# Layer-0 experts: combine weights spread for two pairs on different array rows, low halves and down high halves moved between engines

### What is the reference?

```python
def _L0_ffn_ref(hidden_states, router_w, expert_bias, w_gate, w_down, w_gate_shared, w_down_shared):
    ...
    x = hidden_states.reshape(-1, H)
    logits = x @ router_w.T + expert_bias[None, :]
    probs = jax.nn.sigmoid(logits)
    top_w, top_idx = jax.lax.top_k(probs, TOP_K)
    top_w = top_w / (jnp.sum(top_w, axis=-1, keepdims=True) + 1e-09)
    top_w = top_w * ROUTED_SCALE
    combine = combine.at[jnp.arange(T)[:, None], top_idx].set(top_w)
    h1 = jax.nn.silu(jnp.einsum('th,eih->eti', x, w_gate))
    h1w = h1 * combine.T[:, :, None]
    routed = jnp.einsum('eti,ehi->th', h1w, w_down)
    shared = jax.nn.silu(x @ w_gate_shared.T) @ w_down_shared.T
    return (routed + shared).reshape(B, S, H)
```

### What was edited?

The combine weights, in three bf16 parts, are laid out in groups of 32 rows (3 x 10 used, the rest zero), so that the combine of a pair contracts over 32 rows instead of 120, and that of the next pair over other 32 rows. Two combines are issued together every second step, into four PSUM banks instead of three. All low halves of the activations go to VectorE; the high halves of the down weights go from ScalarE to GpSimd. GpSimd clears the padded array at the stage's start, and the selection matrix is smaller and built with more operations.

```diff
-        self.select0 = sb(ctx, "f0_select", [120, 20, P], BF16)
+        self.select0 = sb(ctx, "f0_select", [P, 5, P], BF16)
...
-    YB, HB, CB, TB = 0, (1, 2, 3), (4, 5, 6), 7
+    YB, HB, CB, TB = 0, (1, 2, 3), (4, 5, 6, 7), 7
...
-        parts = sb("parts", [P, NT, GROUPS, 3, GE], BF16)
+        parts = sb("parts", [P, NT, GROUPS * 4, 32], BF16)
...
                 def down_low(b):
+                    pool.wait_ge(s[f"down_in{b % WR}"], 16 * (b // WR + 1))
+                    if b >= WR:
+
+                        pool.wait_ge(s["y_units"], (b - WR + 1) * PER_BLOCK)
+                    pool.tensor_copy(dh[b % WR][:], raw_d[b % WR][:]).then_inc(s["dh_out"], 1)
                     pool.wait_ge(s["dh_out"], b + 1)
                     pool.tensor_tensor(dl[b % WR][:], raw_d[b % WR][:], dh[b % WR][:].bitcast(F32), ALU.subtract).then_inc(s["dl_out"], 1)
 
-                def low(w):
-                    pool.wait_ge(s["hh_done"], w + 1)
-                    pool.tensor_tensor(hl[w % R][:], hid[w % R][:], hh[w % R][:].bitcast(F32), ALU.subtract).then_inc(s["hl_odd"], 1)
-
+                pool.memset(parts[:].rearrange("p t q c -> p (t q c)"), 0.0).then_inc(s["parts_zero"], 1)
...
-                    pe.matmul(k.bank(CB[w % len(CB)]), k.select0[:, w // PER_BLOCK, :], ct[:, w % PER_BLOCK, :], start=True,
+                    rows = slice(32 * (w % 4), 32 * (w % 4) + 32)
+                    pe.matmul(k.bank(CB[w % len(CB)]), k.select0[rows, w // 16, :], ct[rows, w // 4 % 4, :], start=True,
                               stop=True).then_inc(s["c_done"], 1)
...
-                    if 0 <= w - LEAD < PAIRS:
+                    if 0 <= w - LEAD < PAIRS and (w - LEAD) % 2 == 0:
                         combine(w - LEAD)
+                        combine(w - LEAD + 1)
...
-                    act.activation(flat(dh[b % WR]), flat(raw_d[b % WR]), ACT.Copy).then_inc(s["dh_out"], 1)
...
                 for w in range(LEAD, STEPS):
                     if w - LEAD < PAIRS:
                         weigh(w - LEAD)
-                    if (w - LEAD - 1) % 2 == 0 and 0 <= w - LEAD - 1 < PAIRS:
+                    if 0 <= w - LEAD - 1 < PAIRS:
                         low(w - LEAD - 1)
```

More of the change, by code:

```diff
@@ L304, in later_constants @@
     step(pool.tensor_copy(k.ident_bf[:], k.ident[:]))
-    for select, n, width in ((k.select0[:].rearrange("p j (h c) -> p (j h) c", c=IN0), 40, IN0), (k.select1[:], NE1, P)):
+    for select, n, width, groups in ((k.select0[:].rearrange("p j (h c) -> p (j h) c", c=IN0), 10, IN0, 4), (k.select1[:], NE1, P, 1)):
         step(pool.memset(select, 0.0))
-        for part in range(3):
-            step(pool.affine_select(out=select, in_=select, compare_op=ALU.not_equal, fill=1.0, base=-part * n,
-                                    pattern=[[-1, n], [0, width]], channel_multiplier=1))
+        for group in range(groups):
+            for part in range(3):
+                step(pool.affine_select(out=select, in_=select, compare_op=ALU.not_equal, fill=1.0, base=-32 * group - part * n,
+                                        pattern=[[-1, n], [0, width]], channel_multiplier=1))
     for e in range(NE1):
@@ L1240, in stage_experts_0 @@
     PAIRS = NE0 // 2
-    GE = 40
-    GROUPS = NE0 // GE
-    ROWS = 3 * GE
+    GROUPS, SHARE = 4, 10
     PER_BLOCK = 4
     BLOCKS = PAIRS // PER_BLOCK
-    assert GROUPS == PER_BLOCK and GE == 2 * BLOCKS
+    assert GROUPS * 4 * SHARE == NE0 and 3 * SHARE <= 32
     LEAD, LAG, EARLY = 16, 6, 3
@@ L1260, in stage_experts_0 @@
         shared = sb("shared", [IN0, S])
-        ct = sb("ct", [ROWS, GROUPS, S], BF16)
+        ct = sb("ct", [P, GROUPS, S], BF16)
         lg, prb, rep, comb, rest = (sb(n, [P, NT, NE0]) for n in ("lg", "prb", "rep", "comb", "rest"))
@@ L1274, in stage_experts_0 @@
                  "gate_in0 gate_in1 gate_in2 down_in0 down_in1 down_in2 gh_out gl_out dh_out dl_out "
-                 "h_done c_done act_done hid_done hh_done hl_even hl_odd y_units y_all y_out y_tok")
+                 "h_done c_done act_done hid_done hh_done hl_done parts_zero y_units y_all y_out y_tok")
         s = {n: k.sem("f0_" + n) for n in names.split()}
@@ L1283, in parts_out @@
         def parts_out(t):
-            return ps[0:ROWS, CB[t // 2], :].bitcast(BF16).rearrange("p (t g n) -> p t g n", t=2, n=P)[:, t % 2, :, :]
+            return ps[:, CB[t // 2], :].bitcast(BF16).rearrange("p (t g n) -> p t g n", t=2, n=P)[:, t % 2, :, :]
         def flat(block_of_weights):
@@ L1339, in _ @@
                         down_low(down_block(w))
-                    if (w - LEAD - 1) % 2 and 0 <= w - LEAD - 1 < PAIRS:
-                        low(w - LEAD - 1)
             @block.tensor
@@ L1365, in output @@
                         pe.wait_ge(s["dl_out"], b + 1)
-                    pe.wait_ge(s["hl_odd" if w % 2 else "hl_even"], w // 2 + 1)
+                    pe.wait_ge(s["hl_done"], w + 1)
                     last = split_product(pe, k.bank(YB), (dh[b % WR][:, q, :], dl[b % WR][:, q, :]), (hh[w % R][:], hl[w % R][:]),
@@ L1390, in _ @@
                             for g in range(GROUPS):
-                                last = pe.transpose(parts_out(t)[:, g, :], parts[:, t, g, :, :].rearrange("p a e -> p (a e)"), k.ident_bf[:])
+                                last = pe.transpose(parts_out(t)[:, g, :], parts[:, t, 4 * g:4 * g + 4, :].rearrange("p r c -> p (r c)"), k.ident_bf[:])
                         last.then_inc(s["ptr"], 1)
@@ L1437, in _ @@
                         gate_high(gate_block(w))
[L1438 to L1441, removed]
                     if w == LEAD - EARLY + 1:
@@ L1462, in weigh @@
                     if w >= R:
-                        v.wait_ge(s["hl_odd" if w % 2 else "hl_even"], (w - R) // 2 + 1)
+                        v.wait_ge(s["hl_done"], w - R + 1)
                     v.tensor_tensor(hid[w % R][:], act_h[w % RA][:], k.bank(CB[w % len(CB)]), ALU.mult).then_inc(s["hid_done"], 1)
@@ L1468, in low @@
                     v.wait_ge(s["hh_done"], w + 1)
-                    v.tensor_tensor(hl[w % R][:], hid[w % R][:], hh[w % R][:].bitcast(F32), ALU.subtract).then_inc(s["hl_even"], 1)
+                    v.tensor_tensor(hl[w % R][:], hid[w % R][:], hh[w % R][:].bitcast(F32), ALU.subtract).then_inc(s["hl_done"], 1)
                 layernorm_vector(k, v, k.x)
@@ L1500, in by_block, with by_group @@
                 def by_block(a):
-                    return a.rearrange("p (n g e) -> p g n e", g=GROUPS, e=2)
-                def by_group(a):
-                    return a.rearrange("p g (n e) -> p g n e", e=2)
+                    return a.rearrange("p (n q e) -> p q n e", q=GROUPS * 4, e=2)
+                def by_group(t, part):
+                    return parts[:, t, :, part * SHARE:(part + 1) * SHARE].rearrange("p q (n e) -> p q n e", e=2)
+                v.wait_ge(s["parts_zero"], 1)
                 src = comb
@@ L1508, in _ @@
                     for t in range(NT):
-                        last = v.tensor_copy(by_group(parts[:, t, :, part, :]), by_block(src[:, t, :]))
+                        last = v.tensor_copy(by_group(t, part), by_block(src[:, t, :]))
                     step(last)
@@ L1513, in _ @@
                             last = v.tensor_tensor(by_block(rest[:, t, :]), by_block(src[:, t, :]),
-                                                   by_group(parts[:, t, :, part, :]), ALU.subtract)
+                                                   by_group(t, part), ALU.subtract)
                         step(last)
```

### What does the profiler show before the change?

The page is one execution under the profiler, slowest core; times in us unless marked ns, Lnnn a source line. Parts: engine busy times, 40 slices in busy tenths (PEclk is TensorE's granted clock), DMA queues, the critical chain, the costliest instruction groups (busy, mean ns, idle before and its releaser), DMA issues. The chain is left out here.

```text
span 480.1 us, 6905 instructions; the slowest of 8 cores (470.0 to 480.1 us)
## 1 busy us (share of the span) xinstructions
PE 380.2 (79%) x2124; PEld 271.1 (56%) x2124; DVE 325.1 (68%) x748; ACT 290.5 (61%) x613; POOL 264.5 (55%) x336
## 2 busy tenths in 40 slices
PE   0394778999999947487999999999836677577696
PEld 0273665766666525465677777776524455445685
DVE  5669856777765238667698666667958877264696
ACT  2375656677665115365998888886623778445472
POOL 3599365555544043214599778777851435294063
PEclk9998589999999969868999999999976989979799
DMA  7241000000000000215022222211024000000000
GB/s 167 54 55 31 3 0 1 0 2 1 1 2 1 1 0 0 68 27 172 22 89 87 90 87 87 68 44 45 1 62 201 1 1 2 0 1 1 2 1 11
DMA packets 13160, 17.87 MB, mean 37 GB/s; under 512 B 3580, under 2 KB 7108, under 8 KB 13124
## 3 DMA queue, kind: packets, MB, share of 16 engines
q1 hardware_dynamic: 13124, 17.43, 12.9%
HBM read 17.29 MB, written 0.13 MB: 36 GB/s over the span
## 5 line engine op out<-in xcount | busy, mean ns | idle before, releaser
L1465 DVE TENSOR_TENSOR f_hid<-f_act_h,ps 128x512 f32<-128x512 f32 x80 | 53.5, 684 | 27.9 <-PE ps L1359 19.1
L474 POOL TENSOR_SCALAR a_prob<-a_prob,a_rsum 128x130 f32<-128x130 f32 (+1 forms) x64 | 33.4, 541 | 47.3 <-DVE a_rsum L728 47.3
L1452 ACT ACTIVATE f_act_h<-ps 128x512 f32<-128x512 f32 x80 | 47.4, 602 | 17.9 <-PE ps L250 17.6
L594 ACT ACTIVATE a_prob<-a_sc,a_nmax 128x130 f32<-128x130 f32 (+1 forms) x64 | 35.8, 560 | 32.6 <-DVE a_nmax L717 32.2
L1329 POOL TENSOR_TENSOR f_hl<-f_hid,f_hh 128x512 fp32r<-128x512 f32 x40 | 53.1, 1333 | 3.7 <-ACT f_hh L1424 3.7
L1424 ACT ACTIVATE f_hh<-f_hid 128x512 fp32r<-128x512 f32 x80 | 50.0, 629 | 8.2 <-DVE f_hid L1465 7.9
L248 PE MATMUL ps<-f_hh,f_dh 128*128 128x512 f32 x80 | 45.7, 571 | 0.4 <-POOL f_hl L1329 0.3
L717 DVE CUSTOM_DVE_ANT_0 a_sc<-ps,a_bias 128x130 f32<-128x130 f32 (+1 forms) x64 | 30.0, 491 | 20.5 <-PE ps L250 14.3
L1321 POOL TENSOR_TENSOR f_gl<-f_raw_g,f_gh 128x512 fp32r<-128x512 f32 x20 | 28.1, 1403 | 28.4 <-ACT f_gh L1410 28.4
L1469 DVE TENSOR_TENSOR f_hl<-f_hid,f_hh 128x512 fp32r<-128x512 f32 x40 | 38.9, 972 | 6.5 <-ACT f_hh L1424 5.1
L1602 POOL TENSOR_SCALAR a_prob<-a_prob,a_rsum 128x256 f32<-128x256 f32 (+1 forms) x32 | 18.3, 586 | 30.9 <-DVE a_rsum L1649 30.9
(11 more groups left out here) (363 smaller groups left out, 1099.9 us busy)
## 6 DMA issues: line engine op xcount, KB each, us to landing
f_raw_g<-in_expert_gates SPq DMA_DIRECT2D x20, 256.0 KB, 2.9
f_raw_d<-in_expert_downs SPq DMA_DIRECT2D x20, 256.0 KB, 2.7
f_dense<-in_dense_pairs SPq DMA_DIRECT2D x4, 768.0 KB, 8.5
a_qn<-in_L_attn_w_q SPq DMA_DIRECT2D x1, 512.0 KB, 6.5
a_kn<-in_L_attn_w_kv SPq DMA_DIRECT2D x1, 512.0 KB, 9.1
a_vv<-in_L_attn_w_kv SPq DMA_DIRECT2D x1, 512.0 KB, 10.0
a_vv<-in_L_attn_w_out SPq DMA_DIRECT2D x1, 512.0 KB, 6.1
x_resid<-in_x SPq DMA_DIRECT2D x1, 256.0 KB, 3.6
```

The source lines that it names most:

```text
L474: last = pool.tensor_scalar(prob[:, h % RP, i, 0:keys(i)], prob[:, h % RP, i, 0:keys(i)], rsum[:, h % RP, i:i + 1], 0.0, ALU.mult, ALU.add)
L594: act.activation(prob[:, r, i, 0:keys(i)], sc[i][:], ACT.Exp, scale=-1.0, bias=nmax[:, r, i:i + 1], accum_out=sums[:, r, i:i + 1]).then_in ...
L1452: act.activation(act_h[w % RA][:], k.bank(HB[w % len(HB)]), ACT.Silu).then_inc(s["act_done"], 1)
L1465: v.tensor_tensor(hid[w % R][:], act_h[w % RA][:], k.bank(CB[w % len(CB)]), ALU.mult).then_inc(s["hid_done"], 1)
```

### What were the times without the change?

| | before |
|---|---|
| time, median of three runs | 482.83 us |
| profiled execution, span of the slowest core | 480.1 us |
| TensorE matmul busy | 380.2 us (79%) |
| VectorE busy | 325.1 us (68%) |
| ScalarE busy | 290.5 us (61%) |
| GpSimd busy | 264.5 us (55%) |
| TensorE busy from 250 to 330 us | 20.00 us in each 20 us, granted clock 1.00 |
| ScalarE SiLU (L1452), high half (L1424), block high halves (L1410, L1417) | 602, 629, 625 and 623 ns |
| a one-source operation of 128x512 on GpSimd in a later stage (L1602) | 692 ns |

### What did the forecast say?

VectorE was taken to bound the products' stretch: 110.4 us of work plus 21.6 us of waits for GpSimd, 132 us, 15 us more than before. That gave 497 us, range 482 to 508, with slower at 0.79.

### Faster or slower?

The kernel now needs 0.97% more time.

| | before | after |
|---|---|---|
| time, median of 20 runs | 483.06 us | 488.43 us |
| ratio after / before | | 1.0097, 95% interval 1.0068 to 1.0127 |
| first to last product (VectorE), all eight cores | 116.8 us | 120.9 to 121.0 us |
| last product to the copy of the result (`f_yT`) | 4.7 us | 3.1 us |

The change makes the kernel about 1% slower, some 4.7 us (483.06 x 0.0097). The forecast was 497 us, 14 us more than before. In some executions of any of these kernels the cores of one die are granted a lower clock and the time is longer; the ratios, and the medians given beside them from here on, leave such executions out. For the changed kernel that median is 487.8 us, for the kernel before 483.06 us.

What follows compares the result with a forecast made beforehand.

Steps and rivals of the forecast that it cites:

- TensorE's saving of 9 us lies off the path: Paired part of the layer-0 experts: overlapping combines save TensorE 40 slots, 9 us, but VectorE's work sets the time.
- 6.5 slots: TensorE in the paired part: matmul slots per pair if the two combines overlap fully, 1.50 us instead of 1.62.
- VectorE at 1.38 us a pair, as the new limit: Paired part: VectorE does every product (0.686 us) and subtraction (0.693 us), so 80 pairs need at least 110.4 us.
- the forecast 132 us: Stretch of the 80 products: 110.4 us of VectorE work plus 21.6 us of waits, 15 us more than before.
- exclusion between VectorE's and GpSimd's subtractions: Paired part: about 36 GpSimd subtractions each hold a VectorE subtraction back by about 0.6 us, 21.6 us in all.
- the ends: Both ends of the products' stretch: most of the loss, VectorE's 1.38 us a pair replacing TensorE's 0.92 us.
- The clearing of the padded array: Stage's start: GpSimd's clearing of the weight parts fits in its wait for the layernorm.
- The copy on GpSimd: Paired part: each copy takes 0.69 us, GpSimd's one-source time in the table, and adds nothing to the stretch.

### Why was the prediction right on the direction and wrong on the cause and the size?

**Main cause.** The kernel became 1% slower (ratio 1.0097, 4.7 us), and nearly half of that, the largest part that the traces show, comes from this: combines of 32 rows, overlapping two by two, sit between full-height matmuls, and going from one height to the other and back costs more than the overlap saves. Ordinary starts are 0.23 us apart. The four slots around two 32-row combines took 0.98 us, around two full-height ones 0.92, and two pairs of experts took 3.30 us instead of 3.22. With both combines on the same 32 rows, and so no overlap, the four slots took 1.20 us: the overlap saves 0.22 us and the two borders cost 0.28. With the row-group combines put in alone the kernel was slower by a ratio of 1.0081 (1.0036 to 1.0125); with the engine moves alone the ratio was 0.9999 (0.996 to 1.0038). The row-group combines lengthen the stretch from the first to the last of VectorE's 80 products by 2.2 us, 1.6 of them in 40 pairs in its middle (66.0 us instead of 64.4), and cost nothing in the last 15 pairs. The rest of the 4.7 us is not this price; what is known of it stands under what is left. The Trainium skill, TensorEngine Tiling (Array Packing), Key Properties, says that changing the tiling mode, as opposed to the tile, drains the engine; the delays in these traces fit that, with 0.28 us for the two borders together.

**Step that failed: "TensorE's saving of 9 us lies off the path".** The prediction took 6.5 slots, 1.50 us per pair, if the two combines overlapped fully. They do, but there is no saving: 1.65 us per pair against 1.61. The rows before the change showed only full-height matmuls in this stretch and so could not price the border; the forecast put that price at nothing without a reason. And it was on the path: TensorE set the pace of the steady part before and after, without a gap, and the products that its combines waited for had ended 3.4 us or more before.

**Step that failed: VectorE at 1.38 us a pair, as the new limit.** The prediction added the recorded lengths of a product (0.686 us) and a subtraction (0.693 us). Those records overlap: back to back a new one starts every 0.60 us, 1.20 us a pair (339.23 to 340.43 us in the changed kernel). The rows before the change already said so, two products in 1.28 us. 80 x 1.20 = 96 us and 16 us of waiting for GpSimd make 112 us, less than the 121 us that the stretch took. With all the engine moves and the old combine the 40 pairs in the middle took 64.4 us, exactly as before. Instead of the forecast 132 us the stretch took 120.9 to 121.0 us.

**Luck.** The direction came out right, but not for the reason given: the forecast made the kernel slower through VectorE, and the engine moves alone did not make it slower in a way that shows.

**Right, but of less weight: exclusion between VectorE's and GpSimd's subtractions.** It was put at 21.6 us; the 80 low halves average 891 ns instead of 693, 16 us. In the steady part it fell into VectorE's slack and cost nothing. The Trainium skill, SBUF — State Buffer, Who interferes with whom, says that a VectorE instruction with two SBUF inputs contends with a GpSimd one that reads SBUF and that the later one waits; these traces agree, with low halves of up to 1.56 us while products, which read PSUM, stay at 0.69 us or less.

**Right in kind, too large: the ends.** The prediction expected most of its 15 us at the two ends, where VectorE's 1.38 us a pair was to replace TensorE's 0.92. With the engine moves the last 15 pairs took 19.5 us instead of 17.4: 1.30 us a pair, and 1.16 before, not 0.92. The first 24 took no longer (34.6 to 35.1 us against 35.0). It missed the other side: the last low half is ready sooner, and the last product is now 3.1 us from the copy of the result instead of 4.7, which gives 1.5 us back.

**Small misses.** The clearing of the padded array was to fit in GpSimd's wait; it takes 1.80 us and delays the layernorm by 0.3 us. The copy on GpSimd was to take 0.69 us and takes 0.99.

**What is left.** The stretch of the products and the way from there to the copy of the result give 2.6 to 2.7 us (121.0 + 3.1 against 116.8 + 4.7) and the clearing 0.3. Most of the rest of the 4.7 us (interval 3.3 to 6.1) is found in the routing part, from the first transpose of the layernorm's output to the first product. There every core of these kernels shows one of two courses. In the short one the routing part takes 23.5 to 23.9 us. In the long one three or four of the twelve copies of the combine weights on VectorE (`f_parts`) meet a GpSimd subtraction and are recorded with over 1 us instead of 0.24. TensorE then pauses for 2.6 to 3.8 us before it transposes them, and behind the pause the granted clock is 0.50 (1.2 GHz) for 3.4 to 6.8 us; in the short course the pause is 0.7 us at most and the clock behind it is 1.00. Five of eight cores took the long course before the change, in 27.0 to 27.3 us, and seven of eight after it, in 27.8 to 28.4 us. So on the longest core the routing part is 1.1 us longer, which with 2.6 and 0.3 makes 4.0 us. That is read from one profiled execution of each kernel: whether the change makes the long course likelier was not settled (with the row-group combines alone it was five and six of eight cores, with the engine moves alone three and five).

### What carries over to other kernels?

Overlapping two small-height matmuls between full-height ones was no gain here: count the two borders (0.28 us here) against the slots saved (0.22 us here), and leave the small ones full height unless more than two can stand between two borders (not tried here). For an engine that runs without a pause, take the distance between starts, not the recorded length, as the price of an instruction. When several engines are moved at once, take the stretch apart by where TensorE needs many matmuls a step and where few: the same move can cost at one end and give back in the tail.

### What was not expected of the hardware?

- A 32-row matmul behind a full-height one starts 0.32 us after it instead of 0.23, and the full-height weight load behind the combines starts 0.32 us after theirs instead of 0.01 us.
- Two VectorE subtractions or products of 128x512 with records of 0.68 us start 0.60 us apart.
- The same engine moves leave 40 pairs with seven matmuls each unchanged to within 0.1 us (64.4 us), although over the 80 pairs the extra subtractions and their waits add 35 us of VectorE busy time (73.6 us against 38.8 on core 0).
